# Ordering graph edges by column, then partition, with places summed on TensorE

## The chip, the cores and the metric

One core of a Trainium2 chip runs the whole program as one launch. Its engines are TensorE (PE), VectorE (DVE), ScalarE (ACT), GpSimd (POOL) and SyncE (SP), which issues most transfers; each runs its own instruction list in order, and they meet at semaphores. The metric is device microseconds of an execution, the median of several.

## The reference

3125 nodes with 256 features go through two residual steps.

```
h   = layernorm(x) @ W                                  # 3125 x 256
x   = x + segment_sum(h[dst] * edge_weight, src) + bias # 53125 edges
x   = x + ffn(layernorm(x))                             # graph attention as router, 4 experts
```

In the first step the edges arrive sorted by `dst`; the sum runs over `src`, which is in no order. The second step has a router (attention over 32768 further edges, softmax by node, top 2 of 4 experts) and four feed-forward experts of 256 to 512 to 256. The change touches the preparation of the first step only.

## The kernel before

Nodes lie in NT = 25 tiles of 128. The 53125 edges lie in SBUF as 128 partitions of C1 = 416 columns, an edge's partition being its number divided by 415; the columns are NG = 16 groups of G = 26. The sum over edges is made by chunks of 128 edges that all belong to one tile of `src`: a gather fetches the 128 rows of `h`, a product on PE with a one-hot matrix of the edges' nodes sums them, and DVE adds the result to the tile's rows in `xs`. There are K1 = 440 chunks. Each edge therefore needs a place: its chunk and its lane in the chunk. The stages, in order of time:

1. *Loads and constants.* SP loads sources, destinations and weights of the edges, then keys and small weights; ACT loads x; POOL writes constants (identity, triangle, iotas) and then signals `consts`, on which DVE and PE wait.
2. *Ranks (DVE).* For each tile b, DVE writes an indicator of the edges with source in b (`ind1`, L1217), a running count along the columns (`cum1`, a scan, L1220), and their product (`rank_row`, L1225), in a ring of five; PE sums the products of all tiles into `ranks_p` with an identity (L968), so that each edge finds its rank among its partition's edges of its tile. The running counts at each group's end give counts by partition, tile and group (`cnt`, 128 x 400).
3. *Words (DVE).* Nine instructions pack weight, column and node of each edge into four 16-bit words (L1249 to L1258).
4. *Statistics of the first layer norm (ACT).* For 25 tiles a sum (L595), then a square (L602), each through a ring of five. DVE turns them into the inverse deviation (L1206 to L1213) and the scaled mean (L1261).
5. *Offsets (DVE, L1265 to L1318).* PE has summed the counts over the partitions (all, and those before one's own); DVE, on 128 x 400 elements, scans them by tile, rounds to chunks of 128, and derives for each partition, tile and group the offset of its edges, and for each group the chunks that it fills (`global_chunk`). A small product (L976) turns DVE's chunk ends by tile into a column for `geq`.
6. *Placing (DVE).* 25 predicated copies (L1323) write the offset of each edge under its tile's indicator, into two buffers in turn; their sum and `ranks_p` give the place.
7. *Layer norm and projection* run beside stages 5 and 6: ACT scales a tile (L610), PE transposes (L893), ACT copies (L617), PE multiplies by W (L901), ACT takes the rows (L624), SP stores them to `h_rows`; POOL adds the bias to x (L540). PE's instruction list has L976 ahead of this loop, `geq`'s product behind it, and then the transposes of the router's keys.
8. *Sort.* In 16 turns, one to a group, DVE makes one-hot rows for lane and chunk (L1372 to L1376), PE sums the words into chunks (L996), turns them (L1003), moves them to their global chunk (L1010), and counts tiles of the router's edges (L1018); ACT makes the router's lane one-hots (L705, L717) and moves results on (L688, L693, L699). ACT's and POOL's part waits for `ranks_done`, DVE's signal at the end of stage 6.
9. *Gather and sum* of 440 chunks, with the router's own sort in between; then the second layer norm, the experts, the router, and the combination.

The order of work on each engine is the order of the program text; nothing is planned at run time. The order of a tile's edges in its chunks is by group, then partition, then column.

Of the kernel before, what the change touches and what calls it, by code (L numbers as in the profile page):

```python
# [22 lines left out]
P = 128  # L23
# [34 lines left out]
def gnn_moe_kernel(nc, x, src, dst, edge_weight, W, bias, W_gat, att_src, att_dst, b_gat,  # L58
# [6 lines left out]
    N, D = x.shape  # L65
# [53 lines left out]
    T5 = 5  # L119
    assert NG % 2 == 0 and T2 % 2 == 0 and C2T % 3 == 0 and CG * NG == C2T and K1 // U == MARK_0 + LOOPS  # L120
# [13 lines left out]
    with ctx:  # L134
# [42 lines left out]
        r5, n_ = part(big_t, n_, [T5, C1], F16)  # L177
# [11 lines left out]
        cum1, _ = part(big_w, 0, [NT, C1], F16)  # L189
# [81 lines left out]
        first_g, _ = part(big_h, 0, [NT, NG])  # L271
# [76 lines left out]
        ranks_p = bank[4][:, 0:C1]  # L348
        before_p, counts_p = (bank[b][:, 0:NT * NG] for b in (5, 6))
        turned = bank[5][0:L, 0:PARTS * P // 2].bitcast(BF16)  # L350

# [22 lines left out]
        def agg_bank(u):  # L374
# [4 lines left out]
            counts_ready counts_mm ends_ready ends_mm geq_ready geq_mm rank_rows rank_mm  # L379
# [120 lines left out]
        def _(pool):  # L500
# [19 lines left out]
            steps.mark(pool.memset(first_g[:, :, 0:1], 0.0))  # L520
# [3 lines left out]
                                          pattern=[[1, P]], channel_multiplier=-1))  # L524
            steps.mark(pool.iota(key2[:, 0:NT], pattern=[[P, NT]], base=0, channel_multiplier=1))
# [7 lines left out]
                                          pattern=[[-1, P]], channel_multiplier=1))  # L533
            pool.nop().then_inc(S["consts"], 1)
# [54 lines left out]
        def ln_a_act(act):  # L589

            act.wait_ge(S["ld_x"], 32)
            for t in range(NT):
                if t >= T5:
                    act.wait_ge(S["sums_a"], t - T5 + 1)
                nc.scalar.activation(xn[:, t % T5, :], xs[:, t, :], ACT.Copy, accum_out=mv[:, t, 0:1]).then_inc(S["sums_a"], 1)  # L595
            act.wait_ge(S["sums_a"], NT)
            nc.scalar.activation(bucket[:, 5, :], mv[:, :, 0], ACT.Copy, scale=-1.0 / D).then_inc(S["sums_a"], 1)
            act.wait_ge(S["sums_a"], NT + 1)
            for t in range(NT):
# [65 lines left out]
        def _(act):  # L665
# [9 lines left out]

            ln_a_act(act)
# [209 lines left out]
        def ln_a_pe(pe):  # L886
# [68 lines left out]
        def _(pe):  # L955
# [10 lines left out]
            for b in range(NT):  # L966
                pe.wait_ge(S["rank_rows"], b + 1)
                nc.tensor.matmul(ranks_p, ident_h[:, :], r5[:, b % T5, :], start=(b == 0), stop=(b == NT - 1)).then_inc(S["rank_mm"], 1)  # L968

            pe.wait_ge(S["counts_ready"], 1)  # L970
            flat = cnt[0][:, :, :].rearrange("p b g -> p (b g)")
            nc.tensor.matmul(before_p, tri[:, :], flat, start=True, stop=True)
            nc.tensor.matmul(counts_p, ones[:, :], flat, start=True, stop=True).then_inc(S["counts_mm"], 1)

            pe.wait_ge(S["ends_ready"], 1)
            nc.tensor.matmul(bank[7][0:NT, K1:K1 + 1], bucket[0:1, 3, :], ones[0:1, 0:1], start=True, stop=True).then_inc(S["ends_mm"], 1)  # L976

            pe.wait_ge(S["ld_w"], 16 * (8 + EX + 3))
            ln_a_pe(pe)

            pe.wait_ge(S["geq_ready"], 1)
            nc.tensor.matmul(bank[7][0:1, 0:K1], ones[0:NT, 0:1], geq, start=True, stop=True).then_inc(S["geq_mm"], 1)
# [204 lines left out]
        def _(dve):  # L1187
# [9 lines left out]
            dve.wait_ge(S["ld_dst"], 32)  # L1197
            dve.wait_ge(S["ld_wt"], 32)
# [17 lines left out]
            def indicate(b):  # L1216
                steps.mark(V.tensor_scalar(ind1[:, b, :], tile1, iota_k[:, b:b + 1], None, ALU.is_equal))  # L1217

            def count(b):
# [562 lines left out]
```

## Time and profile before

| | |
|---|---|
| median of 3 runs | 1325.57 us (1325.43 to 1327.3) |
| the profiled execution | 1325.2 us, span 1323.3 us |
| busy: PE, DVE, ACT, POOL | 1041.5, 816.8, 806.1, 759.7 us |
| mean granted clock of PE | 0.877 of full speed |

The profile is of one execution. Busy shares are means over stages with different limits; a group's line may mix shapes, and ends of products on PE are modelled. Times in the rows below are microseconds from the start of the span.

### The profile page before, as it was taken

The page shows a single profiled execution, that of the slowest core. Times are in us where ns is not written, and L with a number is a line of the kernel's source. Part 1 is how long each engine was busy: PE and PEld are TensorE (multiplying, and loading weights), DVE is VectorE, ACT ScalarE, POOL GpSimd, SP SyncE. Part 2 cuts the span into 40 slices and gives each one's busy share as a digit, 9 for nine tenths or more (in the row PEclk, how much of TensorE's full clock was granted, in tenths as well). Part 3 has the DMA queues.
Part 4 walks back from the last instruction along what each step waited for, and adds up shares of the span by engine and source line. Part 5 has one row for each costly group of instructions (what it writes and reads, how often), then busy time and mean ns, then how long its engine had stood idle before and what let it go on. Part 6 is the DMA issues. An engine that isn't in the chain of part 4 may idle for free.

```text
span 1323.3 us, 21759 instructions
## 1 busy us (share of the span) xinstructions
PE 1041.5 (79%) x4589; PEld 699.1 (53%) x4589; DVE 816.8 (62%) x2648; ACT 806.1 (61%) x1970; POOL 759.7 (57%) x811
## 2 busy tenths in 40 slices
PE   1386889657888888776776677999999999999326
PEld 0264556426776767443433333757666665667325
DVE  6999998586877877877777876811020303104457
ACT  4477999925777667499998986643343324333034
POOL 2050000265777777777777776077777777778440
PEclk9896898767777777789899997899999999999558
DMA  4020000233555555333333336412221121212942
GB/s 139 3 97 6 0 0 0 71 91 120 174 188 189 174 174 193 111 104 104 106 103 107 103 106 92 142 27 58 43 56 41 41 58 41 57 41 53 343 165 89
DMA packets 73335, 126.14 MB, mean 95 GB/s; under 512 B 20700, under 2 KB 51234, under 8 KB 73298
## 3 DMA queue, kind: packets, MB, share of 16 engines
q0 software_dynamic: 31728, 64.95, 18.6%
q1 hardware_dynamic: 38428, 57.60, 12.7%
q10 hardware_dynamic: 3142, 3.20, 0.8%
q8 instruction: 12, 0.20, 0.1%
q14 instruction: 25, 0.20, 0.0%
HBM read 102.19 MB, written 23.49 MB: 95 GB/s over the span
## 4 chain that ended last, share of the span: by engine, by line
POOL 25%; DMA 19%; DVE 17%; PE 17%; issue 13%; ACT 6%; DVEq 1%; ACTq 1%; SPq 0%; POOLq 0%
POOL big_g L573 21%; DMA big_m<-h_rows,region 16%; PE bank L1055 10%; POOL big_m L559 3%; PE bank L996 2%; DVE big_w L1220 2%; PE bank L1018 2%; PE bank L1088 1%; DVE xs L1415 1%; ACT big_m L705 1%; ACT big_g L732 1%; DVE big_g L1466 1%; DVE big_g L1376 1%; ACT big_m L717 1%; DMA big_t<-gat_key_rows 1%
## 5 line engine op out<-in xcount | busy, mean ns | idle before, releaser
L559 POOL DMA_INDIRECT big_m<-h_rows,region x440 | 420.4, 955 | 298.3 <-issue 207.0
L1055 PE MATMUL bank<-big_m 128*128 128x256 f32 x880 | 328.1, 495 | 128.9 <-DMA big_m<-h_rows,region 92.6
L573 POOL DMA_INDIRECT big_g<-gat_rows,src_sorted x281 | 281.6, 1002 | 121.0 <-issue 85.3
L1055 PEld LDWEIGHTS bank<-big_m 128*128 128x128 f32 x880 | 183.0, 238 | 248.9 <-issue 109.4
L1415 DVE TENSOR_TENSOR xs<-xs,bank 128x256 f32 x440 | 182.7, 415 | 121.1 <-PE bank L1055 95.7
L1131 PE MATMUL bank<-big_w,big_h 128*128 128x256 f32 x800 | 185.4, 379 | 0.6 <-ACT big_y L804 0.6
L1122 PE MATMUL bank<-big_t,big_w 128*128 (+1 forms) x448 | 175.5, 547 | 1.7 <-DVEq L1578 0.9
L1131 PEld LDWEIGHTS bank<-big_w,big_h 128*128 128x128 f32 x800 | 145.4, 190 | 34.6 <-issue 9.6
L1625 DVE TENSOR_TENSOR big_g<-big_g,region 128x752 f32<-128x752 f32 (+2 forms) x6 | 5.6, 940 | 194.3 <-ACT region L810 194.2
L1122 PEld LDWEIGHTS bank<-big_t,big_w 128*128 128x128 f32 x448 | 79.0, 190 | 87.5 <-issue 82.8
L795 ACT ACTIVATE big_h<-bank,b_sb 128x512 f32<-128x512 f32 (+1 forms) x112 | 69.8, 632 | 89.2 <-PE bank L1122 87.9
L804 ACT ACTIVATE big_y<-bank 128x256 f32<-128x256 f32 x100 | 38.0, 383 | 135.8 <-PE bank L1133 135.8
L1402 DVE TENSOR_SCALAR big_m<-iota_k,region 128x128 f32<-128x128 f32 x315 | 115.4, 368 | 0.0
L784 ACT ACTIVATE big_t<-big_t,region 128x128 f16<-128x128 f16 x324 | 99.7, 388 | 17.8 <-PE bank L1062 14.0
L776 ACT ACTIVATE big_t<-iota,region 128x128 f16<-128x128 f16 x324 | 97.6, 387 | 11.9 <-DVEq L1519 7.9
L1482 DVE SCALAR_TENSOR_TENSOR big_t<-big_t,keyc,tri 128x128 f16<-128x128 f16 x288 | 89.2, 346 | 0.0
L705 ACT ACTIVATE big_m<-iota,region 128x128 bf16<-128x128 f16 x288 | 85.8, 397 | 0.9 <-DVEq L1348 0.9
L751 ACT ACTIVATE big_m<-iota,region 128x128 f32<-128x128 f16 x125 | 39.2, 388 | 75.8 <-PE bank L1055 75.8
L1525 DVE TENSOR_SCALAR big_t<-iota,region 128x281 f16<-128x281 f16 x324 | 75.5, 296 | 0.0
L1062 PE MATMUL bank<-big_t 128*128 128x281 f16 x324 | 59.1, 309 | 7.7 <-ACT big_t L784 7.7
L540 POOL TENSOR_TENSOR xs<-xs,bias_b 128x256 f32<-128x256 f32 x25 | 20.0, 802 | 63.9 <-ACT xn L610 63.8
L996 PE MATMUL bank<-big_g,big_h 128*128 128x304 bf16 x208 | 42.7, 373 | 9.2 <-DVE big_g L1376 9.1
(375 smaller groups left out, 1538.9 us busy)
## 6 DMA issues: line engine op xcount, KB each, us to landing
big_t<-gat_key_rows SPq DMA_DIRECT2D x24, 768.0 KB, 4.9
expert_rows<-big_y SPq DMA_DIRECT2D x24, 512.0 KB, 2.9
big_m<-h_rows,region POOLq DMA_INDIRECT x440
big_g<-gat_rows,src_sorted POOLq DMA_INDIRECT x281, 2.4
big_w<-in_L_ffn_W SPq DMA_DIRECT2D x8, 512.0 KB, 7.7
big_g<-expert_rows SPq DMA_DIRECT2D x7, 512.0 KB, 13.9
h_rows<-big_y SPq DMA_DIRECT2D x25, 128.0 KB, 1.7
xs<-in_x ACTq DMA_DIRECT2D x1, 3072.0 KB
```

Of the source, the lines that this page charges most:

```text
L559: pool.indirect_dma_start(rows[:, k % slots, :], None, table, bass.IndirectOffsetOnAxis(ap=numbers[:, k:k + 1], axis=0)).then_inc(landed[k ...
L573: pool.indirect_dma_start(GT[:, k, :], None, gat_dram, bass.IndirectOffsetOnAxis(ap=src_sorted[:, k:k + 1], axis=0)).then_inc(gat_in[sum(k ...
L705: last = nc.scalar.activation(ol1[:, side, u, :], iota16[:, 0:P], ACT.Square, scale=-1.0, bias=lo2[:, ds(g * CG + u, 1)])
L776: last = nc.scalar.activation(olane2[:, u, :], iota16[:, 0:P], ACT.Square, scale=-1.0, bias=lane2[:, ds(i * U2 + u, 1)])
L784: last = nc.scalar.activation(oval2[:, u, :], olane2[:, u, :], ACT.Copy, scale=val2[:, ds(i * U2 + u, 1)])
L1055: nc.tensor.matmul(agg_bank(u), S1[:, u, :], msgs[:, u, :], start=True, stop=True).then_inc(S["slots_free"], 1)
L1122: last = nc.tensor.matmul(bank[j][:, 0:tokens], W1_sb[:, k, e, j * P:(j + 1) * P], xT[:, k, ds(off, tokens)], start=(k == 0), stop=(k == K ...
L1131: nc.tensor.matmul(bank[4 + t][:, 0:D], h_ff[:, e % 2, j, t * P:(t + 1) * P], W2_sb[:, e, j, :], start=(j == 0), stop=False)
L1402: V.tensor_scalar(S1[:, u, :], iota_k[:, 0:P], loc_s[:, c], w_s[:, c], ALU.is_equal, ALU.mult).then_inc(S["onehot_ready"], 1)
L1415: V.tensor_tensor(acc, acc, agg_bank(u), ALU.add).then_inc(S["agg_free"], 1)
L1482: last = V.scalar_tensor_tensor(same[:, c, :], rows2[:, side, c, 1, :], keyc2[:, ds(k * U2 + c, 1)], tri16[:, :], ALU.is_equal, ALU.mult, ...
L1525: last = V.tensor_scalar(ocol[:, u, :], iota16[:, 0:C2], col2[:, ds(k * U2 + u, 1)], None, ALU.is_equal)
```

## The change

The order inside a tile becomes column, then partition (the group is given by the column, so a bucket of tile and group keeps its edges). A place is then: edges of the tile in earlier columns, plus edges of the tile in the same column in partitions before. Both come from PE. One product per tile with `tile_rows` counts each tile's edges by column, with the tile on the partition (64 x 416, twice: rows 0 and 32 on). One scan along the columns replaces the 25 scans; the offset arithmetic runs on 64 x 16 and 64 x 416 elements, and small products with the triangle `earlier` sum over tiles. Two products per tile then write the places of all columns into a PSUM bank (`spots`, three banks in turn): a triangle over the partitions times the indicator, plus the tile's own row of `base16` (chunk and lane as two 16-bit rows), spread to all partitions by `tile_pick`. These pairs stand in PE's layer norm loop, six behind each tile from the fifth on. The predicated copies read PSUM as wide tiles instead of an offset by group, and there is no `ranks_p`. The statistics of the last nine tiles move from ACT to DVE. DVE waits for destinations and weights only behind the indicators. POOL's constants get `tile_rows`, `earlier` and `upper_h`, and lose `first_g`. `geq`'s product moves ahead of the loop.

```
 POOL, constants
-            steps.mark(pool.memset(first_g[:, :, :], 1.0))
+            steps.mark(pool.memset(earlier[:, :], 0.0))
+            steps.mark(pool.memset(tile_rows, 0.0))          # 128 x 1600, 16 bit
+            for m in (0, 32):
+                steps.mark(pool.affine_select(out=tile_rows[:, :, m:m + NT], ..., pattern=[[1, NT], [-1, NT]], channel_multiplier=0))
+            for m in (0, 32):
+                steps.mark(pool.tensor_copy(earlier[:, m:m + NT + 1], tri[0:NT, 0:NT + 1]))
+            steps.mark(pool.tensor_copy(upper_h[:, :], tri[:, :]))
 ACT
+            act.wait_ge(S["pick_ready"], 1)
+            nc.scalar.activation(tile_pick, pick[:, :].unsqueeze(2).to_broadcast([TWICE, NT, P]), ACT.Copy).then_inc(S["pick_copied"], 1)
-            for t in range(NT):
+            here = NT - STATS_DVE
+            for t in range(here):
...
 PE, in the layer norm's loop
+            def place(b):
+                pe.wait_ge(S["placing_ready"], 5)
+                if b >= 3:
+                    pe.wait_ge(S["spots_taken"], b - 2)
+                nc.tensor.matmul(spots(b), upper_h[:, :], ind1[:, b, :], start=True, stop=False)
+                nc.tensor.matmul(spots(b), tile_pick[:, b, :], base16[:, :], start=False, stop=True).then_inc(S["spots_mm"], 1)
             for t in range(NT + 1):
                 ...
+                if t >= SPOTS_FIRST:
+                    for b in range((t - SPOTS_FIRST) * SPOTS_STEP, min((t - SPOTS_FIRST + 1) * SPOTS_STEP, NT)):
+                        place(b)
 PE, ahead of it
-                pe.wait_ge(S["rank_rows"], b + 1)
-                nc.tensor.matmul(ranks_p, ident_h[:, :], r5[:, b % T5, :], ...)
+                pe.wait_ge(S["marks_ready"], b + 1)
+                last = nc.tensor.matmul(columns_p, tile_rows[:, b, :], ind1[:, b, :], ...)
+            (small products own_first_p, geq, own_local_p; first_p and shift_p, 128 x 416 and 128 x 400)
 DVE
-                V.tensor_tensor_scan(cum1[:, b, :], ...)         # 25 of them
-                V.tensor_tensor(r5[:, b % T5, :], ind1[:, b, :], cum1[:, b, :], ALU.mult)
+            steps.done(V.tensor_tensor_scan(column_ends, ones[0:TWICE, 0:1].to_broadcast([TWICE, C1]), columns_p, 0.0, ALU.mult, ALU.add))
+            ... 14 small instructions, one difference, one comparison
+            for t in here:
+                steps.mark(V.bn_stats(stats[:, t, :], xs[:, t, :]))
+            steps.wait()
+            for t in here:
+                steps.mark(V.bn_aggr(mv[:, t, :], stats[:, t, :]))
+            ... spread_first, spread_shift; inverse deviation; bases (base16); span products
+                dve.wait_ge(S["spots_mm"], b + 1)
                 if b >= 2:
-                    steps.wait_but_last()
+                    dve.wait_ge(S["spots_taken"], b - 1)
+                V.copy_predicated((place1, odd1)[b % 2], ind1[:, b, :].bitcast(mybir.dt.uint16), spots(b)).then_inc(S["spots_taken"], 1)
-            steps.done(V.tensor_tensor(place1, place1, ranks_p, ALU.add))
```

## Rows read from the trace of the kernel before

**Rows 1.** Stages: stretch, length, busy PE, PEld, DVE, ACT, POOL; PE's clock; DMA.
```profile
58.00:94.00 36.00, 32.32 (x153) 24.50 (x154) 34.68 (x74) 27.91 (x75) 19.99 (x25) 0.91 0.26 88
...
109.00:254.00 145.00, 128.11 (x832) 82.35 (x832) 123.98 (x123) 132.40 (x337) 0.00 (x0) 0.86 0.00 0
```

**Rows 2.** The chain of waits from 10 to 101 us, its shares by line.
```profile
by line: DVE big_w L1220 25.4%; DVE big_t L1217 9.6%; DVE big_t L1225 8.0%; DVE region L1323 7.3%; DMA big_g<-in_edge_weight 7.0%; DVE big_g L1323 6.6%; DVE big_g L1293 3.5%; issue 2.8%; DVE big_m L1298 1.5%; DVE big_g L1290 1.1%; DVE big_m
```

**Rows 3.** DVE in order of time: start, duration, line, operation, out<-in, count, idle before.
```profile
10.41 0.38 DVE L1199 TENSOR_SCALAR region<-region 128x416 int32<-128x416 int32 x1 [10.27 <-DMA big_g<-in_edge_weight]
...
12.05 1.82 DVE L1217 TENSOR_SCALAR big_t<-region,iota_k 128x416 f16<-128x416 f32 x5
...
52.55 0.36 DVE L1249 TENSOR_SCALAR big_g<-region 128x416 int32<-128x416 int32 x1
...
55.70 0.18 DVE L1206 TENSOR_SCALAR rstd<-mv 128x25 f32<-128x25 f32 x1
...
63.99 0.37 DVE L1285 CAST big_m<-big_m 128x400 f32<-128x400 int32 x1
...
65.60 0.90 DVE L1289 CAST big_m<-big_m 128x400 f32<-128x400 int32 x1
...
82.46 0.61 DVE L1323 COPY_PREDICATED region<-big_t,bank 128x416 f32<-128x416 uint16 x1
...
94.61 0.59 DVE L1323 COPY_PREDICATED region<-big_t,bank 128x416 f32<-128x416 uint16 x1
```

**Rows 4.** POOL's constants in order of time.
```profile
2.32 0.44 POOL L513 MEMSET big_h<- 128x400 f32 x1
...
4.29 1.51 POOL L518 IOTA iota<- 128x256 f16 x1
...
7.54 0.29 POOL L532 TENSOR_SCALAR_AFFINE_SELECT tri<-tri 128x128 f16<-128x128 f16 x1
```

**Rows 5.** DVE's statistics of the second layer norm, in order of time.
```profile
833.49 8.26 DVE L1546 BATCH_NORM_STATS2 rank<-xs 128x6 f32<-128x256 f32 x25
841.78 1.76 DVE L1549 BATCH_NORM_AGGREGATE mv<-rank 128x2 f32<-128x6 f32 x25
```

**Rows 6.** ACT in order of time.
```profile
20.00 0.42 ACT L595 ACTIVATE xn<-xs 128x256 f32<-128x256 f32 x1 [8.53 <-DMA xs<-in_x]
...
30.37 0.51 ACT L602 ACTIVATE xn<-xs,bucket 128x256 f32<-128x256 f32 x1
...
57.67 1.09 ACT L610 ACTIVATE xn<-xs,mv,rstd 128x256 f32<-128x256 f32 x2 [1.47 <-DVE mv L1261]
...
93.30 0.38 ACT L624 ACTIVATE big_y<-bank 128x256 f32<-128x256 f32 x1 [0.48 <-PE bank L901]
98.99 1.34 ACT L681 ACTIVATE big_w<-bank 96x128 f16<-96x128 f32 x6 [5.31 <-PE bank L988]
101.22 5.36 ACT L705 ACTIVATE big_m<-iota,region 128x128 bf16<-128x128 f16 x18 [0.90 <-DVEq L1348]
...
114.95 0.42 ACT L688 ACTIVATE group_sb<-bank 128x304 bf16<-128x304 f32 x1 [6.12 <-PE bank L996]
```

**Rows 7.** PE in order of time, layer norm and the sort's beginning.
```profile
61.33 1.12 PE L893 MATMUL bank<-ident,xn 128*128 128x128 f32 x4
...
68.59 0.38 PE L893 MATMUL bank<-ident,xn 128*128 128x128 f32 x2
...
109.09 5.83 PE L996 MATMUL bank<-big_g,big_h 128*128 128x304 bf16 x26 [9.07 <-DVE big_g L1376]
...
138.34 1.93 PE L996 MATMUL bank<-big_t,big_h 128*128 128x304 bf16 x13
```

**Rows 8.** Short stretches of the layer norm; columns as in rows 1.
```profile
60.00:62.00 2.00, 0.84 (x5) 0.83 (x6) 1.70 (x6) 0.00 (x0) 0.33 (x1) 0.50 0.00 0
...
66.00:68.00 2.00, 2.00 (x12) 1.49 (x11) 1.93 (x3) 1.57 (x5) 0.90 (x2) 1.00 0.29 98
```

**Rows 9.** Waits between 300 and 832 us: who for whom, total, times, longest.
```profile
PE bank L1055 <- DMA big_m<-h_rows,region: 85.4, 139, 2.1
```

More of the change, by code:

```diff
@@ L188, in gnn_moe_kernel @@
         W2_sb, _ = part(big_w, n_, [EX, KH, D])
-        cum1, _ = part(big_w, 0, [NT, C1], F16)
+        column_ends, n_ = part(big_w, 0, [C1])
+        column_base, n_ = part(big_w, n_, [C1])
+        base_i, n_ = part(big_w, n_, [C1], I32)
+        base16, n_ = part(big_w, n_, [C1], F16)
+        spread_first, n_ = part(big_w, n_, [NG, NT + 1])
+        spread_shift, n_ = part(big_w, n_, [NG, NT])
+        own_i, n_ = part(big_w, n_, [2, NG], I32)
+        below, n_ = part(big_w, n_, [NG, NT + 1])
+        span, n_ = part(big_w, n_, [NG, NT])
+        own_i = own_i[0:TWICE, :, :]
+        spread_first, spread_shift = spread_first[0:NT + 1, :, :], spread_shift[0:NT + 1, :, :]
+        column_ends, column_base, base_i, base16 = (v[0:TWICE, :] for v in (column_ends, column_base, base_i, base16))
         OH, n_ = part(big_w, 0, [C2T, NT], BF16)
@@ L595, in ln_a_act @@
                 nc.scalar.activation(xn[:, t % T5, :], xs[:, t, :], ACT.Copy, accum_out=mv[:, t, 0:1]).then_inc(S["sums_a"], 1)
[L596 to L599, printed above, removed]
+            act.wait_ge(S["sums_a"], here)
+            nc.scalar.activation(bucket[:, 5, 0:here], mv[:, 0:here, 0], ACT.Copy, scale=-1.0 / D).then_inc(S["sums_a"], 1)
+            act.wait_ge(S["sums_a"], here + 1)
+            for t in range(here):
                 if t >= T5:
@@ L1258, in _ @@
             steps.done(V.tensor_copy(pay16[:, 3, :], half(loc1, 0)))
-            dve.wait_ge(S["squares_a"], NT)
+            dve.wait_ge(S["placing_mm"], 1)
+            steps.done(V.tensor_tensor_scan(column_ends, ones[0:TWICE, 0:1].to_broadcast([TWICE, C1]), columns_p, 0.0, ALU.mult, ALU.add))
+            ends = column_ends.rearrange("p (g c) -> p g c", c=G)[:, :, G - 1]
+            begin, place, start, stop, chunks, local, shift = (own_16[:, i, :] for i in range(7))
+            total, number, first_, end_, first_place = (own_1[:, i:i + 1] for i in range(5))
@@ new lines, in _ @@
+            steps.done(V.tensor_scalar(stop, ends, first_place, float(P - 1), ALU.add, ALU.add))
+            steps.done(V.tensor_copy(own_i, own_16[:, 2:4, :]))
+            steps.done(V.tensor_single_scalar(own_i, own_i, 7, ALU.logical_shift_right))
+            steps.done(V.tensor_tensor(chunks, own_i[:, 1, :], own_i[:, 0, :], ALU.subtract))
+            dve.nop().then_inc(S["placing_ready"], 1)
+            here, of_stats = range(NT - STATS_DVE, NT), slice(NT - STATS_DVE, NT)
+            dve.wait_ge(S["ld_x"], 32)
@@ L1270, in _ @@
-            total, number, last_, end_, first_ = (bucket[:, i, :] for i in range(5))
-            steps.done(V.tensor_scalar(total, cnt[1][:, :, NG - 1], float(P - 1), None, ALU.add))
-            steps.done(V.tensor_copy(bucket_i[:, :], total))
-            steps.done(V.tensor_single_scalar(bucket_i[:, :], bucket_i[:, :], 7, ALU.logical_shift_right))
-            steps.done(V.tensor_copy(number, bucket_i[:, :]))
-            steps.done(V.tensor_tensor_scan(end_, ones[:, 0:NT], number, 0.0, ALU.mult, ALU.add))
@@ L1314, in _ @@
[L1314 to L1318 removed]
+            steps.done(V.scalar_tensor_tensor(place, shift, float(P), start, ALU.mult, ALU.add))
+            steps.done(V.tensor_tensor(place, place, begin, ALU.subtract))
@@ L1327, in _ @@
+            dve.wait_ge(S["spots_taken"], NT)
             dve.wait_ge(S["ld_keys"], 32)
```

168 lines of the change are left out of this document (82 added, 86 removed).

## The prediction

> **What bounds the kernel now.** I read the slices of the page first (where each engine is busy), then the stages one by one, then the chain of waits through the first stages, then each engine's instructions in order of time. From 58 to 94 us VectorE (DVE) is busy 34.68 of 36 us, while TensorE (PE) and ScalarE (ACT) run the layer norm and projection beside it; from 109 to 254 us, the sort's sixteen turns, ACT is busy 132.40 of 145 us, PE 128.11 and DVE 123.98 [rows 1]. The reader is to see two regimes: up to 101 us one engine alone, then three that pace each other. The chain of waits from 10 to 101 us confirms the first: its pieces are DVE's, led by the scans of L1220 with 25.4% of 91 us (23.1 us for 25, so 0.92 each), the indicators with 9.6%, the products of L1225 with 8.0%, the predicated copies of L1323 with 7.3 and 6.6% [rows 2]. So the order of the edges is worked out on DVE, serially, and everything else waits at its end: ACT starts the first turn of the sort at 101.22, after 0.90 us of waiting for DVE's last order [rows 6], and PE its first sums at 109.09 after 9.07 us for DVE's first one-hot rows [rows 7]. The layer norm's own chain ends at 93.30 + 0.38 = 93.68 [rows 6]. It started late, at 57.67, again after DVE [rows 6].
>
> The question is thus what comes last once DVE's part is shorter. I rebuild the time axis of the first 100 us; all later stages hang on it by semaphores, and none of their work is edited.
>
> **The change, part by part.**
>
> *Constants on POOL.* POOL's last constant ends at 7.54 + 0.29 = 7.83 [rows 4], and DVE starts at 10.41, held by the edge weights' DMA [rows 3]. The wait for weights and destinations moves behind the indicators, so constants or sources now decide. Added: a memset of 1600 columns (400 take 0.44, so 1.5 to 1.8 [rows 4]), two selects of 625 columns, three small copies and one small memset (0.6 together); gone are the 400-column memset and a small one (0.5 of engine time). The selects are the unknown: 128 columns in one dimension take 0.29; were that all fixed cost, two take 0.6; were it proportional, 2.8; at the pace of the two-dimensional iota (256 columns in 1.51) 7.4 [rows 4]. I take 2.4, nearest the proportional one, as it is the same operation. Constants end at 7.83 + 1.5 + 0.1 + 2.4 + 0.2 = 12.0, with ends at 10 and 17. DVE starts at 12.0, 1.6 later than now.
>
> *Indicators and counts.* Start to first indicator is 12.05 - 10.41 = 1.64 now; 25 indicators at 1.82 / 5 each make 9.1 [rows 3], the small selector 0.2: 22.9. The 25 scans and 25 products are gone. PE counts columns behind each indicator (25 products of 416 columns) and ends with them. The nine unchanged word operations take 55.70 - 52.55 = 3.15 [rows 3]: 26.1. One scan of 416 columns, 0.92: 27.0. Then 14 instructions on one to sixteen columns at 0.2 (the 25-column one takes 0.18 [rows 3], plus the hand-over), one product difference and one comparison of 416 to 440 columns at 0.6: 4.0, so 31.0. PE's small products between them are asked for one or more DVE instructions before they are read; left open they cost up to 0.5 each, 1.0 in all.
>
> *Statistics.* Nine tiles at 8.26 / 25 and 1.76 / 25 [rows 5] are 3.6, with two waits and two small instructions 4.2: 35.2. The two spread products, 416 and 400 columns with broadcast, take 0.6 to 1.0 each, with two small ones 2.0: 37.2. ACT meanwhile copies the 3200-column selector before x lands, hidden under the wait that now ends at 20.00; 16 sums at (30.37 - 20.00) / 25 end at 26.6, the mean at 27.0, 16 squares at 0.5 at 35.0 [rows 6], the table for the root near 36.3. So DVE is last by about a microsecond; with all 25 tiles on ACT it would be ACT, near 43. Root and scaling stay: 57.67 - 55.70 = 1.97 [rows 3, 6]. The layer norm starts at 39.2 instead of 57.67.
>
> *Layer norm with placements inside.* Today PE sees the first tile only at 61.33, 3.66 after its scaling began, because it stands behind a product that waits for DVE's totals [rows 6, 7]; that wait is gone, PE's spread products end before 39, and 0.65 (one tile's scaling) is left: 39.9. Tile 5 comes 68.59 - 61.33 = 7.26 later [rows 7]: 47.1. By then DVE must have the bases: two small instructions, one wide broadcast sum, five wide conversions, three wide operations on the spans, 4.9 in all: 44.1. Beside POOL's bias additions, which now fall here, the same conversion can take 0.90 instead of 0.37 [rows 3]; five times 0.53 gives 46.7, still in time, but with 0.4 left. From tile 5 on six placements stand behind each tile on PE, and PE's next transposes, so ACT and the stores too, wait behind them. A placement is two products of 416 columns; at the full clock 13 of 304 columns take 1.93, so 0.20 each and 2.4 for twelve [rows 7], with a tile's own 1.2 on PE 3.6. DVE takes a placement in (94.61 - 82.46) / 24 = 0.51 [rows 3], 3.0 for six, and with three banks it works on while PE turns to its tile, but idles some tenths until PE's next product. I take 3.8 an iteration; 3.2 if all of it overlaps, 4.6 if each hand-over shows. That is 2.6 more than a tile alone, four times, and 0.6 for the last placement: 11.0. Tiles 5 to 24 take 93.68 - 68.59 = 25.1 without it [rows 6, 7]. End: 47.1 + 11.0 + 25.1 = 83.2, not 93.68.
>
> What PE's clock makes of this: it stood at 0.50 of full speed (1.2 GHz) from 60 to 62 us, after PE had idled, and at 1.00 (2.4 GHz) from 66, after it had been busy since 61.33 [rows 8]. The seven microseconds to tile 5 already contain such a slow start. In the sort, where PE is busy 88% with gaps in every turn, the clock is 0.86 in the mean [rows 1]. The Trainium skill, page "TensorE: Matmul & The Clock Gate", section "HAM oscillation — how this bites in real kernels", holds that a PE which waits for others between bursts runs the next burst at the lower clock, which speaks against tying PE to DVE's copies one by one; by it the time is that of the first rival below. The sort's 0.86 bears it out in part.
>
> *Hand-over to the sort.* DVE's copies end near 63; the key and place conversions behind them, which now lie between the last copy's end and ACT's start (94.61 + 0.59 to 101.22 [rows 3, 6]) lose one sum and take 5.5, so its order is ready at 68.5 and its first one-hot rows 7.9 later at 76.5, ahead of PE. What is late next is the layer norm on PE and ACT. The six copies of the keys take 1.34 [rows 6], with the transposes ahead of them about 1.9: ACT starts the sort at 85.1 instead of 101.22. The first turn's squares and threshold take 7.6 on ACT; today it then idles 6.12 until 114.95 for PE's first sums [rows 6], which wait for DVE. Now those rows exist and PE's 26 products take at most 5.83 [rows 7], less than ACT's 7.6, so that idle time is gone too: ACT's second turn starts at 92.7 instead of 114.95, 22.3 earlier. From there ACT and PE pace the sort as today.
>
> *Gathers.* The sources of a tile come in another order, but each bucket of tile and 26 columns keeps its edges and its place, and the count of gathers stays 440. I take nothing; there is no row for another order, so from below and above I allow 0.05 us on each of the 139 waits of PE for a gather (0.61 each now [rows 9]): -7 to +7.
>
> **Sum.** +1.6 for the start, and the rest of DVE's and PE's axis, give -22.3 in all. The profiled execution took 1325.2 us (span 1323.3 and 1.9 around it): 1302.9. The median of the runs, 1325.57, lies 0.4 higher: 1303.
>
> **Rivals.** (1) *PE placed at the lower clock.* Twelve products at 5.83 / 26 for 304 columns [rows 7] are 3.7, a tile at most doubled 2.3: 6.0 an iteration instead of 3.8, four times, and 1 for the tile after: +10, so 1313. For: PE is paced by another engine there, and the sort's 0.86 [rows 1]; against: by the sum above PE is busy 3.6 of 3.8 us, and its gaps are tenths. (2) *The sort gives the head start back.* If its turns are also held by DVE's rows in a way that only the early ones hide, the 6.1 of ACT's removed idle time return and only 101.22 - 85.1 = 16.1 stays: 1309. For: DVE is busy 123.98 of 145 us there [rows 1]; against: ACT is the fuller. (3) *The gathers' order makes it slower.* PE already waits 85.4 us in 139 waits for them [rows 9]. Rows of one gather now run through the table some 26 times instead of once. From 0.16 us more a wait (22.3 / 139) the change loses; with 0.25 more it costs 35 and ends at 1338. Against: the rows are as many, as large, and as far apart as before. (4) *Nothing moves*, 1325: the placements wait for bases that come ten microseconds late and the constants reach their upper end; the rows give slack against each, not against all.
>
> **How the numbers follow.** Forecast 0.60, its own range 1295 to 1312 (constants -2 to +5, placements -2.4 to +3.3, small products and spreads ±1, gathers ±7; independent, so joined as the root of their squares, -8 and +9). Rival 1: 0.14; rival 2: 0.12; a gain of more than 30 us, if sort turns also shorten on a PE that starts warm: 0.04; rival 4: 0.04; rival 3: 0.06. The range 1293 to 1315 takes in the forecast, rival 2 and most of rival 1. A change below 0.2% (2.7 us) can't be told from none in this kernel. Faster 0.60 + 0.14 + 0.12 + 0.04 = 0.90, same 0.04, slower 0.06.
>
> **What would show it.** Right: DVE's first instruction near 12; ACT's first scaling near 39; placements from 47 to 63 in groups of six with PE at 1.00; ACT's first turn of the sort near 85, held by the key copies and no longer by DVE; its second within 8 us; the sort's end near 232 instead of 254, and all later stages as long as before. Wrong: predicated copies a microsecond apart (placements mis-sized); PE below 1.00 between 47 and 63 (rival 1); a second turn later than 95, or turns over 9.3 us (rival 2); more than 85 us of PE waiting for gathers (rival 3).

## The result, and the profile after

The changed kernel takes 1303.76 us (median of 4 runs, 1301.22 to 1304.81), the kernel before on the same chip 1326.43 us (4 runs, 1325.43 to 1328.41): a ratio of 0.983, interval 0.9812 to 0.9849. The forecast was 1303. The profiled execution took 1303.06 us, with a span of 1301.3 us and a mean granted clock of 0.879.

The first view is the chain of waits from 10 to 93 us by line, the counterpart of [rows 2].

```profile
by line: PE bank L938 29.5%; DVE big_t L1266 10.2%; PE bank L930 9.1%; PE bank L946 8.4%; PE bank L945 7.8%; ACT big_m L742 6.3%; issue 4.3%; DVE rank L1313 3.7%; PE bank L1025 2.1%; PE bank L1026 1.6%; ACT big_w L718 1.3%; DVE big_w L1325 
```

DVE's scans led this chain before; now PE's projection (L938), its transposes (L930) and the placement products (L945, L946) do, with 55% together. The stage is bound by another engine. In the windows (columns as in [rows 1]) this reads:

```profile
30.00:36.00 6.00, 1.53 (x4) 1.04 (x5) 4.99 (x25) 5.70 (x20) 0.00 (x0) 0.50 0.00 0
...
38.00:44.00 6.00, 5.96 (x19) 4.43 (x20) 5.60 (x11) 3.26 (x9) 3.18 (x4) 0.54 0.07 23
...
46.70:65.00 18.30, 18.30 (x75) 7.95 (x73) 13.64 (x24) 5.21 (x14) 3.56 (x5) 1.00 0.11 37
```

From 46.7 to 65 us, where the placements lie, PE is busy all the time at a clock of 1.00 and DVE only 13.64 of 18.30 us. From 30 to some 43 us, where PE first waits and then begins the layer norm, its clock is 0.50 (1.2 GHz).

POOL's constants, for [rows 4]:

```profile
2.41 1.42 POOL L541 MEMSET big_h<- 128x1600 f16 x1
...
7.55 1.85 POOL L553 TENSOR_SCALAR_AFFINE_SELECT big_h<-big_h 128x625 f16<-128x625 f16 x2
...
11.07 0.28 POOL L566 CAST upper_h<-tri 128x128 f16<-128x128 f32 x1
```

DVE in order of time, for [rows 3]:

```profile
11.44 0.38 DVE L1246 TENSOR_SCALAR region<-region 128x416 int32<-128x416 int32 x1 [11.29 <-POOLq L568]
...
27.64 0.14 DVE L1300 TENSOR_SCALAR own<-own 64x1 f32<-64x1 f32 x1
...
29.37 3.04 DVE L1313 BATCH_NORM_STATS2 rank<-xs 128x6 f32<-128x256 f32 x9
...
35.76 0.31 DVE L1256 RECIPROCAL rstd<-rstd 128x25 f32<-128x25 f32 x1 [0.76 <-ACT rstd L640]
...
38.09 0.82 DVE L1338 CAST big_w<-big_w 64x416 int32<-64x416 f32 x1
...
42.55 0.57 DVE L1347 TENSOR_TENSOR big_w<-big_w,bank 128x400 f32<-128x400 f32 x1
...
47.48 0.62 DVE L1357 COPY_PREDICATED region<-big_t,bank 128x416 f32<-128x416 uint16 x1 [3.28 <-PE bank L946]
...
49.65 0.63 DVE L1357 COPY_PREDICATED region<-big_t,bank 128x416 f32<-128x416 uint16 x1
50.21 0.62 DVE L1357 COPY_PREDICATED big_g<-big_t,bank 128x416 f32<-128x416 uint16 x1
51.90 0.62 DVE L1357 COPY_PREDICATED region<-big_t,bank 128x416 f32<-128x416 uint16 x1 [1.07 <-PE bank L946]
...
77.66 6.49 DVE L1407 TENSOR_TENSOR big_g<-big_g,region 128x1976 bf16<-128x1976 bf16 x4
```

The reader is to see the start at 11.44, released by POOL and no longer by the weights' DMA; the 0.76 us of waiting for ACT's root at 35.76; the bases signalled at 43.12, behind L1347; the copies 0.56 apart; and the 1.07 us in which DVE waits for PE ahead of each further group of six.

PE in the same time, for [rows 7]:

```profile
34.78 1.75 PE L1025 MATMUL bank<-big_w,ones 26*128 26x416 f32 x2 [4.47 <-DVEq L1328]
36.33 1.54 PE L1026 MATMUL bank<-big_w,ones 25*128 25x400 f32 x2
37.94 1.09 PE L930 MATMUL bank<-ident,xn 128*128 128x128 f32 x4
...
45.51 0.44 PE L930 MATMUL bank<-ident,xn 128*128 128x128 f32 x2
45.78 1.13 PE L938 MATMUL bank<-w_sb,xnT 128*128 128x256 f32 x4
46.75 0.34 PE L945 MATMUL bank<-big_t,upper_h 128*128 128x416 f16 x1
47.02 0.35 PE L946 MATMUL bank<-big_w,big_h 64*128 64x416 f16 x1
47.30 0.35 PE L945 MATMUL bank<-big_t,upper_h 128*128 128x416 f16 x1
...
50.10 0.44 PE L930 MATMUL bank<-ident,xn 128*128 128x128 f32 x2
...
51.24 0.34 PE L945 MATMUL bank<-big_t,upper_h 128*128 128x416 f16 x1
```

One iteration of six placements and a tile goes from 46.75 to 51.24, 4.49 us: 12 products 0.28 apart, 3.35, and 1.14 for the tile. ACT, for [rows 6], then DVE's first instruction behind the sort, after (L1419) and before:

```profile
37.20 1.09 ACT L645 ACTIVATE xn<-xs,mv,rstd 128x256 f32<-128x256 f32 x2 [1.47 <-DVE mv L1332]
...
84.02 0.38 ACT L659 ACTIVATE big_y<-bank 128x256 f32<-128x256 f32 x1 [0.48 <-PE bank L938]
84.81 1.12 ACT L718 ACTIVATE big_w<-bank 96x128 f16<-96x128 f32 x6 [0.41 <-PE bank L1037]
85.83 5.36 ACT L742 ACTIVATE big_m<-iota,region 128x128 bf16<-128x128 f16 x18
...
93.34 0.40 ACT L725 ACTIVATE group_sb<-bank 128x304 bf16<-128x304 f32 x1
```

```profile
233.17 0.62 DVE L1419 TENSOR_SCALAR region<-bank 128x440 int32<-128x440 int32 x1 [12.36 <-PE bank L1059]
```

```profile
253.82 0.62 DVE L1388 TENSOR_SCALAR region<-bank 128x440 int32<-128x440 int32 x1 [11.26 <-PE bank L1010]
```

The sort's first turn starts 15.39 us earlier (101.22 to 85.83), its second 21.61 earlier (114.95 to 93.34), and its end is 20.65 earlier. The rest of the program keeps that:

| profiled execution | sort starts (ACT) | sort ends (DVE) | second layer norm | span |
|---|---|---|---|---|
| before | 101.22 | 253.82 | 833.49 | 1323.3 |
| after | 85.83 | 233.17 | 813.27 | 1301.3 |
| after, again (e5) | 84.86 | 231.74 | 810.85 | 1291.5 |
| after, third time (e12) | 86.53 | 232.66 | 812.42 | 1301.3 |
| e1, 128-row operands | 82.87 | 229.16 | 809.85 | 1300.7 |
| e2, idle products ahead of the spread products | 85.63 | 232.69 | 811.96 | 1293.9 |
| e3, edges by descending partition | 85.05 | 232.02 | 812.77 | 1299.4 |
| e9, products grouped by kind | 85.86 | 233.61 | 813.46 | 1304.7 |
| e10, bias additions later | 85.59 | 233.33 | 813.72 | 1303.3 |
| e6, e1 and four placements a tile | 81.38 | 229.20 | 810.08 | 1292.1 |
| e7, e6 and PE busy ahead of the layer norm | 79.53 | 225.76 | 804.71 | 1291.1 |
| e11, e7 and bias additions later | 79.51 | 225.97 | 807.91 | 1298.6 |
| e4, all statistics on ACT | 93.53 | 240.97 | 821.47 | 1307.7 |
| e8, before, nine statistics on DVE | 104.64 | 257.73 | 839.27 | 1318.5 |

The three traces of the changed kernel agree within 1.7 us at the first two boundaries and 2.4 at the third. The 1.7 us at the first lie ahead of the placements: PE begins tile 5 at 45.51, 44.55 and 46.20, and the sort starts 40.31 to 40.33 us after that in all three. But what follows the second layer norm took 488.0, 480.7 and 488.9 us. Totals of single executions differ by that much whatever the change (the before kernel with e8's edit took 479.2 us there, e1 490.9), so the experiments below are read at the boundaries first.

### The profile page after: what moved, and what is told of

Read it like the earlier page. It is cut to its first block, busy times and chain, and to the rows that moved or that the text cites. A ratio compares the mean times of both kernels' runs of the same rounds, so it can differ in the third digit from the quotient of the medians.

```text
span 1301.3 us, 21831 instructions
## 1 busy us (share of the span) xinstructions
PE 1054.1 (81%) x4641; PEld 703.4 (54%) x4641; DVE 782.9 (60%) x2600; ACT 801.3 (62%) x1935; POOL 768.7 (59%) x816
## 4 chain that ended last, share of the span: by engine, by line
POOL 26%; PE 22%; DMA 19%; issue 14%; DVE 9%; ACT 8%; ACTq 1%; DVEq 1%; SPq 0%; POOLq 0%
POOL big_g L607 21%; DMA big_m<-h_rows,region 17%; PE bank L1104 9%; POOL big_m L593 3%; PE bank L1045 2%; PE bank L1137 2%; ACT big_m L742 2%; PE bank L1067 2%; PE bank L938 2%; ACT big_g L769 1%; DVE big_g L1497 1%; DVE xs L1446 1%; ACT big_m L754 1%; POOL big_m L619 1%; PE bank L1111 1%
## 5 line engine op out<-in xcount | busy, mean ns | idle before, releaser
L1104 PE MATMUL bank<-big_m 128*128 128x256 f32 x880 | 324.5, 489 | 132.4 <-DMA big_m<-h_rows,region 97.8
L788 ACT ACTIVATE big_m<-iota,region 128x128 f32<-128x128 f16 x125 | 39.2, 389 | 76.3 <-PE bank L1104 76.3
L574 POOL TENSOR_TENSOR xs<-xs,bias_b 128x256 f32<-128x256 f32 x25 | 24.8, 1001 | 49.7 <-ACT xn L645 49.6
L1111 PEld LDWEIGHTS bank<-big_t 128*128 128x128 f16 x324 | 34.2, 107 | 31.4 <-issue 13.7
```

The lines of the kernel that those rows point to most:

```text
L1104: nc.tensor.matmul(agg_bank(u), S1[:, u, :], msgs[:, u, :], start=True, stop=True).then_inc(S["slots_free"], 1)
L1111: last = nc.tensor.matmul(into[:, 0:C2], oval2[:, u, :], ocol[:, u, :], start=False, stop=False)
```

## Experiments

**What a placement product costs (e1, e9).** The products stand 0.28 apart, where 0.20 was forecast. They alternate between a stationary operand of 128 rows (L945) and one of 64 (L946). The suspicion: a weight load isn't pulled under the running product when the row count changes. e1 pads the second operand to 128 rows with zeros.

```
-        tile_pick = tile_pick[0:TWICE, :, :]
...
-  pick = sb("pick", [TWICE, NT])
+  pick = sb("pick", [P, NT])            # ident rows, so rows from 64 on pick nothing
...
+            steps.mark(V.memset(base16_all[TWICE:P, :], 0.0))
...
-  nc.tensor.matmul(spots(b), tile_pick[:, b, :], base16[:, :], ...)
+  nc.tensor.matmul(spots(b), tile_pick[:, b, :], base16_all[:, :], ...)
```

> Both products of a placement get a stationary operand of 128 rows (the selector's and the bases' rows 64 to 127 are zero); everything else as in the changed kernel. In the changed kernel each of the two products takes 0.28 us at the full clock, its weight load starting only when the product before it has streamed, and six placements with a tile take 4.49 us instead of the 3.8 forecast. Theory A (the alternation of 128 and 64 stationary rows keeps the load from being pulled ahead): products go at about 0.20, six placements and a tile at 3.8, bound by VectorE's copies and the three banks; ACT's first turn of the sort comes 2.5 to 3 us earlier (83), time 1301. Rival B (the load is held by the semaphore waits of the first product, or 416 columns of 16 bits simply cost 0.28): nothing moves, 0.28, 4.49, 1303.8. Rival C (VectorE's copies pace TensorE: 0.56 each, as much as a pair of products): products get shorter in the trace but the iteration stays at 4.3 to 4.5.

Weight loads of the changed kernel, then of e1, then e1's products:

```profile
47.01 0.09 PEld L946 LDWEIGHTS bank<-big_w,big_h 64*128 64x128 f16 x1 [0.39 <-issue]
47.29 0.10 PEld L945 LDWEIGHTS bank<-big_t,upper_h 128*128 128x128 f16 x1 [0.19 <-issue]
```

```profile
46.88 0.10 PEld L946 LDWEIGHTS bank<-big_w,big_h 128*128 128x128 f16 x1
47.06 0.10 PEld L945 LDWEIGHTS bank<-big_t,upper_h 128*128 128x128 f16 x1
```

```profile
46.88 0.34 PE L945 MATMUL bank<-big_t,upper_h 128*128 128x416 f16 x1
47.06 0.34 PE L946 MATMUL bank<-big_w,big_h 128*128 128x416 f16 x1
47.23 0.34 PE L945 MATMUL bank<-big_t,upper_h 128*128 128x416 f16 x1
...
50.72 0.34 PE L945 MATMUL bank<-big_t,upper_h 128*128 128x416 f16 x1
```

In e1 the load for the product at 47.06 starts at 46.88, with the product before it; in the changed kernel the load for the product at 47.02 starts at 47.01. The pitch is 0.175 instead of 0.28 though more rows are multiplied, and an iteration takes 3.84 (46.88 to 50.72) instead of 4.49. It isn't shorter since DVE now paces it: ahead of the seventh, ninth and eleventh product PE waits for a free bank, and the twelve take 2.75 us (46.88 to 49.63) where 12 x 0.175 would be 2.10. 1300.06 us (4 runs, 1292.92 to 1302.42), 0.9812 of before, interval 0.9772 to 0.9852; the sort starts 2.0 to 3.7 us before the three traces of the changed kernel. Counted from tile 5 it starts after 37.23 us instead of 40.3, so 3.1 less, where one iteration at 0.65 less, the three others at 0.73 less (3.77 each) and a last placement at 0.2 less make 3.0.

e9 keeps the 64 rows but orders the products by kind: three of 128 rows, then three of 64.

```
-                nc.tensor.matmul(spots(b), upper_h[:, :], ind1[:, b, :], start=True, stop=False)
-                nc.tensor.matmul(spots(b), tile_pick[:, b, :], base16[:, :], start=False, stop=True)
+                for b in bs:      # three b at a time
+                    nc.tensor.matmul(spots(b), upper_h[:, :], ind1[:, b, :], start=True, stop=False)
+                for b in bs:
+                    nc.tensor.matmul(spots(b), tile_pick[:, b, :], base16[:, :], start=False, stop=True)
```

> The stationary operands stay as the change has them (128 rows for the count product, 64 for the base product), but three count products go ahead of three base products. Theory A (a change of the stationary row count between neighbours keeps the next weight load from being pulled under the running product): inside a triple neighbours start 0.175 us apart, across a change of kind 0.28. Rival (every load of 64 rows is exposed, whatever stands ahead): base products 0.28 apart throughout, count products 0.175. Rival (two kinds of moving operand or accumulating on a bank cost it): all three base products 0.28 and the count ones too, as before.

```profile
45.68 0.69 PE L946 MATMUL bank<-big_t,upper_h 128*128 128x416 f16 x3
46.31 0.70 PE L948 MATMUL bank<-big_w,big_h 64*128 64x416 f16 x3
```

Three products of 64 rows end 0.70 after they began; with 0.35 for one, as above, neighbours are 0.175 apart. From the first of 128 rows to the first of 64 it is 0.63 = 2 x 0.175 + 0.28. So it is neither the 64 rows nor the accumulation, it is the change of the row count, here between 128 and 64. The grouping itself gains nothing, as each triple waits for three free banks: the sort starts at 85.86, 41.3 us after tile 5 instead of 40.3 (one run, 1306.45 us).

**PE's clock ahead of the layer norm (e2, e7, with e6 between).** e2 puts ten idle products of 512 columns ahead of the two spread products. e6 has e1's operands and four placements behind each tile instead of six; e7 is e6 with those ten products and six more behind the spread products.

```
 e2, e7   +            for n in range(10):
          +                nc.tensor.matmul(bank[0][:, 0:512], ident_h[:, :], iota16[:, :], start=True, stop=True)
                       pe.wait_ge(S["placing_ready"], 4)
 e7       +            for n in range(6): (the same, ahead of the layer norm's loop)
 e6, e7   -    SPOTS_FIRST, SPOTS_STEP = 5, 6
          +    SPOTS_FIRST, SPOTS_STEP = 5, 4
```

> Ten idle products of 512 columns into an unused bank are put on TensorE ahead of its wait for the spread matrices, where it idles from 30.3 to 34.8 us and where the granted clock is 0.50; nothing else changes. Theory A (the 7.57 us from the first tile to tile 5 of the layer norm contain a start at the lower clock): the clock stands at 1.00 when the layer norm begins, tile 5 comes after 5.9 to 6.2 us, the placements, the projection's end and the sort start about 1.5 us earlier, time 1302.3. Rival B (the first tiles are slow because ACT's and TensorE's pipeline fills): no change in the 7.6 us, time 1303.8. Rival C: the idle products delay the spread products: later by up to 1 us.

> Stationary operands of 128 rows for both products of a placement, as in the earlier run with these, and four placements behind each tile of the layer norm instead of six (from tile 5 to 11). Theory A (with products of 0.175 us the three banks and VectorE's copies of 0.51 pace six placements, 3.84 us with a tile; with four, TensorE is never held): a tile with four placements takes 1.2 + 1.4 = 2.6 to 2.8 us, ACT starts the sort at 80.5 to 81.5 (85.8 in the changed kernel, 82.9 with six), time 5 us below the changed kernel. Rival B (the sort then waits for VectorE's first one-hot rows, which were ready at 81.5): ACT starts earlier, but its second turn comes no earlier than 90.4, and the time equals that with six.

> The kernel with 128 rows and four placements a tile, and idle products of 512 columns on TensorE: ten ahead of its wait for the spread matrices and six behind the spread products, up to the layer norm's first transposes. In the run with ten alone the clock rose to 1.00 at about 33 us and was back at 0.50 at 37, before the first transposes at 38. Theory A (the clock falls in the 1.5 us without work): now it stays at 1.00, tile 5 comes 6.0 instead of 7.5 us behind the first, and all starts 1.5 us earlier than without idle products. Rival B (the pipeline's filling, not the clock): tile 5 stays at 7 to 7.5 us. Rival C: the bases are then late (ready at 43.2, plus up to 1 us), and placements wait.

Windows of e2, then PE of e2 and of e7:

```profile
34.00:36.00 2.00, 1.21 (x4) 0.66 (x4) 1.03 (x4) 1.77 (x4) 0.00 (x0) 1.00 0.00 0
36.00:37.00 1.00, 0.52 (x2) 0.00 (x0) 0.86 (x5) 0.00 (x0) 0.00 (x0) 0.60 0.00 0
37.00:38.00 1.00, 0.00 (x0) 0.02 (x1) 0.90 (x5) 0.73 (x2) 0.00 (x0) 0.50 0.00 0
```

```profile
38.02 1.09 PE L930 MATMUL bank<-ident,xn 128*128 128x128 f32 x4 [1.50 <-ACT xn L645]
...
45.46 0.38 PE L930 MATMUL bank<-ident,xn 128*128 128x128 f32 x2
```

```profile
37.78 0.93 PE L930 MATMUL bank<-ident,xn 128*128 128x128 f32 x4
...
43.15 0.44 PE L930 MATMUL bank<-ident,xn 128*128 128x128 f32 x2
```

e2's clock rose to 1.00, but PE then waited 1.50 us for the first scaled tile and began it at 0.50 again: tile 5 came 7.44 after the first, no better than in the changed kernel, whose three traces have 7.57 (37.94 to 45.51), 6.54 and 7.86. The spread products' 1.4 us bought a wait for ACT: the first transposes need ACT's scaling, at 37.20 + 0.65 as forecast. 1300.8 us, 0.9838, interval 0.9809 to 0.9867, no other than the changed kernel's three ratios (0.983, 0.9822, 0.985). In e7 PE was kept busy until the tile came; tile 5 follows in 5.37 us, where e6, the same kernel without idle products, takes 7.27. So 1.9 us of these are the low clock (1.2 to 2.5 beside the three traces), and the sort starts at 79.53 instead of 81.38.

e6 starts the sort 1.5 us before e1 and ends it at the same time (229.20 and 229.16), which looks like a head start given back. Its waits show PE held 1.4 and 1.3 us in the first two turns by DVE's rows (L1408), which the changed kernel never waits for. But e7 has these two waits as well and ends its sort at 225.76, 6.0 us before e5. And the sort's own length scatters by as much: 146.1 to 147.3 us in the three traces of the changed kernel and 147.8 in e9, whose sort is not edited, beside 147.8 in e6 and 146.3 in e1. So a loss in e6 is not shown. Totals: e6 1298.69 us (6 runs), 0.9816, interval 0.9792 to 0.984; e7 1298.98 us (6 runs), 0.9814, interval 0.979 to 0.9838; e5, the changed kernel itself beside them, 1300.2 us (7 runs), 0.9822, interval 0.98 to 0.9845. The totals don't separate them, and the 5 us that e6's theory expected don't show in them.

e5 is the changed kernel without an edit:

> The changed kernel itself, to stand beside the next two on the same chip. Expected: 0.982 to 0.984 of the kernel before.

**POOL beside DVE (e10, e11, e12).** POOL's bias additions take 0.73 us in most places, and 11.15 / 7 = 1.6 where DVE's first row products (6.49 for four) run beside them:

```profile
74.65 11.15 POOL L574 TENSOR_TENSOR xs<-xs,bias_b 128x256 f32<-128x256 f32 x7 [0.41 <-ACT xn L645]
```

e10 moves the additions behind the sort's third turn, two a turn; e11 does the same to e7; e12 is the changed kernel again; its sort starts at 86.53, a little later than the 84.9 to 85.9 expected of it.

```
-            for t in range(NT):
-                pool.wait_ge(S["xn_ready_a"], t + 1)
-                pool.tensor_tensor(xs[:, t, :], xs[:, t, :], bias_b[:, :], ALU.add)
             pool.wait_ge(S["ranks_done"], 1)
             ...
+            pool.wait_ge(S["xn_ready_a"], NT)
+            for t in range(NT):
+                if t % 2 == 0:
+                    pool.wait_ge(S["tile_hots_ready"], 3 + t // 2)
+                pool.tensor_tensor(xs[:, t, :], xs[:, t, :], bias_b[:, :], ALU.add)
```

> The changed kernel, with POOL's 25 bias additions moved out of the layer norm: two at a time behind DVE's rows of the sort's turns 3 to 15. Theory A (POOL's additions and DVE's wide instructions slow each other wherever both run): L1338 to L1340 take 0.36 to 0.45 instead of 0.82, 0.78, 0.78; the four products of the first rows (L1407) 4.5 instead of 6.49; DVE's first rows are ready 3 to 5 us before the 84.15 of the changed kernel. As PE comes to them only at 86, held by ACT, ACT's start of the sort stays at 84.9 to 85.9 and the second turn at 92.4 to 93.4; the sort's end stays at 231.5 to 234, since two additions a turn cost DVE at most 1.5 us of idle time. Rival (what slows these instructions is PE's or ACT's traffic, POOL is not involved): they take 0.78 and 6.49 as before.

> The kernel with 128-row operands, four placements a tile and PE kept busy before the layer norm (where PE waited 1.42 and 1.32 us for DVE's rows, and the sort ended at 225.76), with the same late bias additions. Theory A (DVE's rows, slowed by POOL, are the next bound once PE is faster): these two waits of PE go or fall under 0.4, the sort starts at 79.5 as before and ends 1.5 to 2.7 us earlier, at 223 to 224.3. Rival (the turns are held by ACT anyway): the waits go and the sort still ends at 225 to 226.5.

> The changed kernel again, for the spread of its total beside the two others on the same chip: sort start 84.9 to 85.9, sort end 231.7 to 233.2, total 1300 to 1304; what differs between executions lies behind the second layer norm (480 to 490 us).

DVE of e10 (lines moved down by one):

```profile
38.53 0.37 DVE L1339 CAST big_w<-big_w 64x416 int32<-64x416 f32 x1
...
74.56 4.48 DVE L1408 TENSOR_TENSOR big_g<-big_g,region 128x1976 bf16<-128x1976 bf16 x4
...
141.49 5.42 DVE L1408 TENSOR_TENSOR big_t<-big_g,region 128x1976 bf16<-128x1976 bf16 x4
```

Conversions fall from 0.82, 0.78, 0.78 to 0.37 each, the products from 6.50 in e12 to 4.48: the interference is shown, by moving one side of it. The Trainium skill, page "SBUF — State Buffer", section "Who interferes with whom", says that DVE's instructions with two inputs in SBUF and its fast copies and casts share a port pair with GpSimd; these runs agree, with 0.37 against 0.82 for a cast and 4.48 against 6.50 for the products. In the sort, where the additions now run, both slow each other again: two additions take up to 5.30 us instead of 1.42 there, and DVE's products of those turns 4.89 to 5.43 instead of 4.48.

The first rows are ready at 79.04 instead of e12's 84.86 (0.95 of that lies ahead, in an earlier end of the copies), and the end does not move: sort end 233.33 against 232.66, total 1306.25 us (4 runs, 1305.07 to 1306.89), 0.9868, interval 0.9841 to 0.9894, beside e12's 1303.25 us (5 runs, 1302.42 to 1306.19), 0.985, interval 0.9826 to 0.9874. In e11 both of PE's waits for DVE's rows are gone and the sort still ends at 225.97, not at the 223 to 224.3 of its theory: its rival held. The additions slow DVE's later products there too, but PE waits for none of them, so the turns go at ACT's and PE's pace. e11 is the fastest of these three, 1299.33 us (5 runs, 1298.63 to 1300.39), 0.9812, interval 0.979 to 0.9835; its runs lie below all of e12's, by 3.9 us in the median, though the two intervals overlap.

**The order of the edges (e3).** The triangle of the count product is turned round, so that a column's edges are numbered from the last partition up.

```
-                nc.tensor.matmul(spots(b), upper_h[:, :], ind1[:, b, :], ...)
+                nc.tensor.matmul(spots(b), tri16[:, :], ind1[:, b, :], ...)
```

> The triangle in the first product of a placement is the other one, so that the edges of a tile and column are ordered by descending instead of ascending partition; no instruction is added or taken away. Theory A (the order of sources inside a bucket does not matter to the gathers): time within 1.5 us of the changed kernel, 1302.3 to 1305.3, waits of TensorE for gathers 85 to 92 us as in both kernels. Rival B (order matters: ascending rows help, descending ones hurt): those waits grow by 10 us or more and the time with them.

PE's waits for gathers between 278 and 810 us (total, times, longest), changed kernel and e3:

```profile
PE bank L1104 <- DMA big_m<-h_rows,region: 89.9, 144, 2.1
```

```profile
PE bank L1104 <- DMA big_m<-h_rows,region: 82.1, 135, 1.7
```

0.62 and 0.61 us a wait, 0.61 before [rows 9]; the stretch from the sort's end to the second layer norm is 580.1 after, 580.75 here, 579.67 before. 1302.12 us (1301.12 to 1303.94), 0.985, interval 0.9821 to 0.988. The changed kernel's other two traces have 79.2 us in 125 waits and 84.3 in 137, so e3's lower total is scatter. The order carries no cost that these traces show, in three orders tried.

**The nine statistics (e4, e8).** e4 is the changed kernel with all 25 tiles' statistics on ACT; e8 is the kernel before with nine of them on DVE.

```
 e4   -    STATS_DVE = 9
      +    STATS_DVE = 0
 e8   +            for t in range(NT - 9, NT):
      +                V.bn_stats(stats[:, t, :], xs[:, t, :]) ... V.bn_aggr(mv[:, t, :], stats[:, t, :])
           (ahead of the inverse deviation; ACT's loops end at NT - 9)
```

> The nine tiles' statistics go back to ScalarE (all 25 there), the rest is the changed kernel. Theory A (ScalarE's statistics and VectorE's bases end within a microsecond of each other, so that the split carries part of the gain): ScalarE's squares end at 42.8 instead of 34.2, the root's table 1.3 later, the layer norm starts 8.6 us later (45.8) and everything behind it too: 1312.4. Rival B (the layer norm is hidden behind VectorE's placing and one-hot rows, so it can start later at no cost): VectorE's own part gets 4 us shorter, and the time moves by less than 3 us.

> The kernel before, with only the statistics of nine tiles moved from ACT to VectorE (ahead of the inverse deviation). Theory A (in the kernel before VectorE alone sets the first 100 us, so the move by itself costs what it puts there): VectorE's 3.8 us of statistics and 0.4 around them come on the path, ACT's first turn of the sort at 105.4 instead of 101.2, time 4.2 us longer, 1.003. Rival B (the layer norm's later stages or the sort hide it): no change.

PE of e4 and ACT of e8:

```profile
46.15 1.09 PE L930 MATMUL bank<-ident,xn 128*128 128x128 f32 x4 [11.18 <-ACT xn L645]
```

```profile
104.64 5.36 ACT L706 ACTIVATE big_m<-iota,region 128x128 bf16<-128x128 f16 x18 [0.95 <-DVEq L1359]
```

Without the move the layer norm starts 8.2 us later, and the total is 1311.38 us (5 runs, 1309.39 to 1314.45), 0.9918, interval 0.989 to 0.9946. In the old kernel the same move delays the sort by 3.4 us and the time is 1329.55 us (10 runs), 1.0033 of before, interval 1.0014 to 1.0051. The edit is a loss alone and a gain of some 8 us once DVE's part would end before ACT's, as it does in e4, where PE waits for ACT.

## Why the prediction was right

The mechanism held in each stage: the scans go, DVE's order is no longer last, the layer norm moves up, PE and ACT end the stage, ACT's 6.12 us of idle time in the sort's first turn vanish. The placements were mis-sized, and other terms made up for it; that the total came within 1 us is luck. Measured twice more beside the kernel before, the gain was 23.8 us (e5) and 20.4 us (e12), where 22.3 was forecast.

- *Constants and start.* The two selects took 1.85 (2.4 forecast, nearest the proportional price), the memset 1.42 (1.5). DVE started at 11.44, forecast 12.0.
- *DVE's part up to the layer norm.* Scaling began at 37.20, not 39.2: 0.56 of it the start, 0.5 the indicators, 0.6 the instructions on few columns, most of which cost 0.14 to 0.18 and not 0.2 (L1300 above), 0.5 the spread products and 0.2 the statistics. Some 0.4 went the other way: I had DVE last by about a microsecond, but ACT's root came last, and DVE waited for it (L1256 above).
- *First transposes.* 37.94, not 39.9; PE's two spread products, 1.75 and 1.54 at the low clock, end at 37.87 and so PE came as late as ACT. I had put their end "before 39" and called it no bound. Tile 5 came 7.57 later, 7.26 forecast.
- *The bases.* In time: 43.12 (44.1 forecast), with placements at 46.75, but 5.9 us behind the start of the scaling and not 4.9. The three conversions did run into POOL's additions, 0.8 each, as allowed for.
- *The placements, the term that was mis-sized.* "I take 3.8 an iteration": 4.49. The term 0.20 a product came from products whose neighbours have operands of equal shape [rows 7]; in this alternation it is 0.28 (e1, e9). Four iterations cost 13.8 beside the tiles' own time and not 11.0, so +2.8. It stayed inside the bound of 4.6. The layer norm ended at 84.40 instead of 83.2.
- *The sort's start.* 1.43 from there instead of 1.9: 85.83, forecast 85.1. Second turn 7.51 later, as said. Up to the first transposes 2.0 had been gained on the forecast, the placements took 2.8.
- *The sort and after.* Second turn 21.61 earlier (22.3 forecast), sort end 20.65: 1.0 given back on the way, 0.5 in e5 (22.58 and 22.08) and nothing in e12 (20.92 and 21.16). From the sort's end to the second layer norm +0.4, and behind it -1.8, in the stage that varies by chance. Together -22.1 in the profiled pair.

The rivals: (1) PE's clock was 1.00 in all placements, and PE had no gap there. The Trainium skill's section "HAM oscillation — how this bites in real kernels" (page "TensorE: Matmul & The Clock Gate") speaks of a PE that waits between bursts; by e2 that does happen here, ahead of the layer norm, at the 1.9 us between e6 and e7. (2) The sort did not give the head start back. (3) The order of edges costs nothing that shows (e3). My sign for this rival, more than 85 us of waiting for gathers, did come up in the first trace with 89.9, but it lies inside the scatter (79.2, 84.3 and 89.9 in one kernel, 85.4 before) and says nothing. (4) The bases came in time.

Where I was right with less than I thought: DVE's first rows were forecast for 76.5 and came at 84.15, since the copies ended 3 later and POOL's additions stretched what follows (e10). PE came for them at 85.99, held by ACT's key copies, so a slack of 8.6 us had shrunk to under 2.

## What to carry to other kernels

When a serial chain on one engine is taken away, rebuild the time axis of all the others up to the next common point; the gain is the distance to whichever comes last there, and an edit that looks unrelated (here nine tiles' statistics) can be what makes it come in time, though it is a loss alone. Take the price of a small product from neighbours of the same shape in the same alternation, and pad an operand with zeros where that makes the shapes equal. Read a small gain at a reproducible boundary in the trace, not in a total that a later, unrelated stage scatters by 8 us.

## What the runs showed of the hardware

- Products of 416 columns with a 128-column f16 stationary operand follow each other in 0.175 us at 2.4 GHz when neighbours load the same number of rows, 128 or 64, and in 0.28 where the number changes; the load itself takes 0.09 to 0.10 either way. The Trainium skill, page "TensorE: Matmul & The Clock Gate", section "Part 2: What happens when you issue a matmul", has loads pulled ahead of running products when their row groups don't conflict or they go to the background buffer, and the row count without effect on the load's time; the trace agrees on the load's time and for equal row counts, and shows that a change between 128 and 64 rows prevents the overlap (the load for the product at 47.02 starts at 47.01).
- PE's granted clock was at 1.00 through 34 to 36 us in e2, PE stopped at 36.5, and from 37 to 38 it was 0.50. A burst of idle products only helped when it lasted until the work came (e7: tile 5 after 5.37 us, e6 without it 7.27).
- POOL's additions and DVE's two-input products slow each other: 0.73 to 1.6 us for one addition, 1.12 to 1.62 for one product.
